# Channel mixing of the third layer placed inside its edge pass, two PSUM banks for slot sums and query products, later additions

## The diff under test

`edge_pass` gets a parameter `beside`, an object whose steps are issued by each engine at the end of each iteration, and the third layer gives it a `ChannelMix`: the key, value and gram products of one tile in each of iterations 1 to 25, the softmax of the gram in the iterations behind, and from iteration 39 on one tile in every three iterations through nine steps (query product, norm, two-layer perceptron, addition to `X`). The stages that did this after the pass are gone; the ring of the `ee` pass has 5 buffers instead of 6. For all four calls, the slot sums and the turned one-hots go to two alternating banks (`to_act`), the query products to two (`own_ps`), `topT_ps` and `back_ps` share one, `turn` runs five iterations ahead instead of three, `own` three instead of two, `keep` one later, and scaling, totals and additions one iteration later. ScalarE's order begins with `weigh`. Lines of context are left out:

```diff
-def edge_pass(nc, edge, table, kind, H, dv, row_width, per_target, scores, acc, const, name, ring, more=(), lent=None, tops=False):
+def edge_pass(nc, edge, table, kind, H, dv, row_width, per_target, scores, acc, const, name, ring, more=(), lent=None, lent_whole=None, lent_top=None, tops=False, beside=None):
...
-    HOTS, PARTS = 11, 7
+    HOTS, PARTS = 14, 8
...
-        top = sb("top", [128, 16, H])
...
-        upto, whole = sb("upto", [8, 2, BLOCK * NP]), sb("whole", [8, BLOCK * NP])
...
-        turn_ps = ps("turn_ps", [128, 4, 128]) if QW else None
-        own_ps = ps("own_ps", [128, 512]) if QW else None
-        part_ps, weight = ps("part_ps", [128, 512]), ps("weight", [128, SLOTS, 64])[:, :, 0:H]
-        topT_ps, back_ps = ps("topT_ps", [128, 512]), ps("back_ps", [128, 512])
+        to_act = [ps(f"to_act{n}", [128, 512]) for n in range(2)]
+        own_ps = [ps(f"own_ps{n}", [128, 512]) for n in range(2)] if QW else None
+        weight = ps("weight", [128, SLOTS, 64])[:, :, 0:H]
+        topT_ps = back_ps = ps("topT_ps", [128, 512])
...
+        def part_ps(g):
+            return to_act[(g + 1) % 2][0:NP, 0:VW]
...
+        def turn_ps(g):
+            return to_act[(g + 1) % 2][0:NP, D:512].rearrange("p (q n) -> p q n", q=2)[:, :, 0:NP]
...
             def _(sp):
+                if beside is not None:
+                    beside.sync(sp)
...
                 def turn(g):
...
-                    if g:
-                        pe.wait_ge(turned_sb, g)
+                    if g >= 2:
+                        pe.wait_ge(turned_sb, g - 1)
...
                 def own(g):
...
-                    if g:
-                        pe.wait_ge(own_used, g)
+                    if g >= 2:
+                        pe.wait_ge(own_used, g - 1)
...
                 def sum_slots(g):
...
-                    if g:
-                        pe.wait_ge(part_kept, g)
+                    if g >= 2:
+                        pe.wait_ge(part_kept, g - 1)
+                    if QW and g + 4 < G:
+                        pe.wait_ge(turned_sb, g + 5)
...
-                        ins = pe.matmul(part_ps[0:NP, 0:VW], const["eye"][0:NP, 0:NP], values(g)[:, s, :], start=(s == 0), stop=(s == SLOTS - 1))
+                        ins = pe.matmul(part_ps(g), const["eye"][0:NP, 0:NP], values(g)[:, s, :], start=(s == 0), stop=(s == SLOTS - 1))
...
                 def flip(b):
...
-                        pe.wait_ge(scanned, b)
+                        pe.wait_ge(gap_ready, b)
+                        pe.wait_ge(lowered, b)
...
                 def flip_back(b):
...
-                    if b:
-                        pe.wait_ge(lowered, b)
...
-                for i in range(-3, G + 7):
-                    if 0 <= i - 6 < G:
-                        total(i - 6)
-                    if QW and 0 <= i + 3 < G:
-                        turn(i + 3)
+                for i in range(-5, G + 8):
+                    if 0 <= i - 7 < G:
+                        total(i - 7)
...
-                    if QW and 0 <= i + 2 < G:
-                        own(i + 2)
+                    if QW and 0 <= i + 5 < G:
+                        turn(i + 5)
+                    if QW and 0 <= i + 3 < G:
+                        own(i + 3)
+                    if beside is not None:
+                        beside.tensor(pe, i)
...
                 def turned_copy(g):
...
+                    if 0 <= g - 6 < G:
+                        act.wait_ge(slot_summed, g - 5)
...
                 def keep(g):
...
+                    if QW and g + 6 < G:
+                        act.wait_ge(turned, g + 7)
...
-                    act.copy(part[0:NP, g % PARTS, 0:W].rearrange("p (h v) -> p h v", h=H)[:, :, 0:dv], part_ps[0:NP, 0:VW].rearrange("p (h v) -> p h v", h=H)).then_inc(part_kept, 1)
+                    act.copy(part[0:NP, g % PARTS, 0:W].rearrange("p (h v) -> p h v", h=H)[:, :, 0:dv], part_ps(g).rearrange("p (h v) -> p h v", h=H)).then_inc(part_kept, 1)
...
-                for i in range(-4, G + 7):
-                    if 0 <= i + 4 < G:
-                        one_hot(i + 4)
-                    if QW and 0 <= i + 3 < G:
-                        turned_copy(i + 3)
+                for i in range(-6, G + 8):
...
+                    if QW and 0 <= i + 4 < G:
+                        turned_copy(i + 4)
+                    if 0 <= i - 2 < G:
+                        keep(i - 2)
...
-                        if i == b * BLOCK + 4:
+                        if i == b * BLOCK + 5:
...
-                    if 0 <= i - 1 < G:
-                        keep(i - 1)
+                    if 0 <= i + 6 < G:
+                        one_hot(i + 6)
+                    if beside is not None:
+                        beside.scalar(act, i)
...
-                    carry = low[0:H, :] if b == 0 else upto[0:H, 1 - n, BLOCK * NP - 1:BLOCK * NP]
-                    dve.tensor_tensor_scan(upto[0:H, n, 0:m], fresh[0:H, n, 0:m], topT_ps[0:H, 0:m], carry, ALU.add, ALU.max)
-                    dve.drain()
+                    carry = low[0:H, :] if b == 0 else held[0:H, 1 - n:2 - n]
+                    dve.tensor_tensor_scan(upto[0:H, 0:m], fresh[0:H, n, 0:m], topT_ps[0:H, 0:m], carry, ALU.add, ALU.max)
+                    dve.drain()
+                    dve.tensor_copy(held[0:H, n:n + 1], upto[0:H, m - 1:m])
...
-                    dve.tensor_tensor_scan(whole[0:H, 0:m][:, ::-1], ending[0:H, n, 0:m][:, ::-1], upto[0:H, n, 0:m][:, ::-1], -FAR, ALU.add, ALU.max).then_inc(scanned, 1)
+                    dve.tensor_tensor_scan(whole[0:H, 0:m][:, ::-1], ending[0:H, n, 0:m][:, ::-1], upto[0:H, 0:m][:, ::-1], -FAR, ALU.add, ALU.max).then_inc(scanned, 1)
...
-                for i in range(-4, G + 7):
+                for i in range(-4, G + 8):
...
+                    for b in range(BLOCKS):
+                        if i == b * BLOCK + 5:
+                            fall_behind(b)
...
-                        add(i - 6)
+                        scale(i - 6)
+                    if 0 <= i - 7 < G:
+                        add(i - 7)
...
+                        if i == b * BLOCK + 6:
+                            lower(b)
...
-                        if i == b * BLOCK + 4:
-                            fall_behind(b)
-                        if i == b * BLOCK + 5:
-                            lower(b)
-                    if 0 <= i - 5 < G:
-                        scale(i - 5)
+                    if beside is not None:
+                        beside.vector(dve, i)
...
-            edge_pass(nc, edge, keys_values, "dot", 8, 32, 2 * D, Q_all, 32 ** -0.5, acc, const, "ae", ring=3, more=[spare], lent=X[0:8, 16:24, :].rearrange("p a f -> p (a f)"))
+            edge_pass(nc, edge, keys_values, "dot", 8, 32, 2 * D, Q_all, 32 ** -0.5, acc, const, "ae", ring=3, more=[spare], lent=X[0:8, 16:24, :].rearrange("p a f -> p (a f)"),
+                      lent_whole=flat(start.P2[0:8, :, :])[:, 0:BLOCK * NP], lent_top=X[:, 24, 0:128].rearrange("p (n h) -> p n h", h=8))
...
+class ChannelMix:
+    FIRST, SECOND, EACH, STAGES, EPS = 1, 39, 3, 9, 1e-5
...
+        self.a, self.b = k.ps("bank_a", [128, 512]), k.ps("bank_b", [128, 512])
...
+    def turns(self, i):
+        one = i - self.FIRST
+        middle = i - self.FIRST - T - 2
+        later = []
+        for s in range(self.STAGES - 1, -1, -1):
+            t, off = divmod(i - self.SECOND - s, self.EACH)
+            if off == 0 and 0 <= t < T:
+                later.append((s, t))
+        return one, middle, later
...
+    def tensor(self, pe, i):
+        const, XT, a, b = self.const, self.XT, self.a, self.b
+        ones = const["ones"][0:1, 0:NP]
...
+        if 0 <= one - 1 < T:
+            t = one - 1
+            pe.wait_ge(self.kv_kept, t + 1)
+            for m in range(2):
+                ins = pe.matmul(b[:, m * 128:(m + 1) * 128], self.kv[0:NP, t % 2, m * 128:(m + 1) * 128], self.kv[0:NP, t % 2, D + m * 128:D + (m + 1) * 128], start=False, stop=True, skip_group_check=True)
+            ins.then_inc(self.grammed, 1)
+        if 0 <= one < T:
+            t = one
+            if t == 0:
+                pe.wait_ge(self.loaded, self.LOADS)
+                pe.matmul(b[:, 0:D], const["zeros"][0:1, 0:128], const["zeros"][0:1, 0:D], start=True, stop=True)
+            else:
+                pe.wait_ge(self.kv_kept, t)
+            for q in range(2):
+                pe.matmul(a[0:NP, :], XT[:, q, self.tile(t)], self.wkv[:, q, :], start=(q == 0), stop=False)
+            pe.matmul(a[0:NP, :], ones, self.b_kv[:, :], start=False, stop=True).then_inc(self.kv_made, 1)
...
+        for s, t in later:
+            if s == 0:
+                if t == 0:
+                    pe.wait_ge(self.M_kept, 1)
+                elif t == 1:
+                    pe.wait_ge(self.x_kept, 1)
+                else:
+                    pe.wait_ge(self.nT_kept, t - 1)
...
+            if s == 4:
+                pe.wait_ge(self.n_kept, t + 1)
```

(140 more changed lines are left out.)

99 lines of the change are left out of this document (added).

## The program it belongs to

```python
x = x + _L2_gnn_ref(xn, edge_index, edge_attr_2, ...) + _L2_mix_ref(xn[None], ...)[0]

def _L2_gnn_ref(...):                                  # edge attention, "mix" pass
    messages = h_fwd[src] * direction[:, 0:1] + h_rev[src] * direction[:, 1:2]
    scores = leaky_relu(einsum('ef,hf->eh', messages, attn_forward[0]))
    exp_scores = exp(scores - scores.max(axis=0, keepdims=True))
    norm = exp_scores / (segment_sum(exp_scores, dst)[dst] + 1e-10)
    outs = [segment_sum(messages * norm[:, hd:hd + 1], dst) for hd in range(H)]

def _L2_mix_ref(...):                                  # channel mixing
    q, k, v = qkv[0], qkv[1], qkv[2]                   # x @ w_qkv + b_qkv, 4 heads of 64
    attn = softmax(einsum('bhnd,bhne->bhde', k * scale, v), axis=-1)
    x = x + einsum('bhde,bhne->bhnd', attn, q)
    h = _layernorm(x, norm_g, norm_b)
    return x + gelu(h @ w_fc1 + b_fc1) @ w_fc2 + b_fc2
```

## Baseline

| | before |
|---|---|
| time, median of 3 runs | 13106.81 us (13082.87 to 13126.57) |
| the profiled execution: time / span | 13103.97 us / 13101.7 us |
| mean granted clock of TensorE | 0.713 |
| PE (matmul) busy | 7610.7 us (58%) |
| DVE (VectorE) busy | 6123.9 us (47%) |
| POOL (GpSimd) busy | 6086.8 us (46%) |
| ACT (ScalarE) busy | 1878.9 us (14%) |

### Its profile

The page is one execution under the profiler, slowest core; times in us unless marked ns, Lnnn a source line. Parts: engine busy times, 40 slices in busy tenths (PEclk is TensorE's granted clock), DMA queues, the critical chain, the costliest instruction groups (busy, mean ns, idle before and its releaser), DMA issues. The chain is left out here.

```text
span 13101.7 us, 110130 instructions
## 1 busy us (share of the span) xinstructions
PE 7610.7 (58%) x30836; PEld 5934.3 (45%) x30836; DVE 6123.9 (47%) x16984; ACT 1878.9 (14%) x4737; POOL 6086.8 (46%) x6180
## 2 busy tenths in 40 slices
PE   4555464266765355595677573545564936666456
PEld 3333343255554355464566432433354835545334
DVE  6566655488885322222122244656531134444456
ACT  0112010011111111120122011111111201111001
POOL 1666556466661366405666406666401026666100
PEclk9566555577777555597788786777787967777777
DMA  1122122266673111103333502222503313335300
GB/s 47 57 61 61 35 81 63 70 183 184 183 176 63 11 8 8 13 8 90 91 92 91 58 11 47 47 47 46 32 8 102 110 56 96 95 95 91 37 4 22
DMA packets 453079, 878.39 MB, mean 67 GB/s; under 512 B 172337, under 2 KB 264849, under 8 KB 451735
## 3 DMA queue, kind: packets, MB, share of 16 engines
q0 software_dynamic: 277568, 621.62, 22.0%
q1 hardware_dynamic: 174926, 249.90, 5.9%
HBM read 815.00 MB, written 56.08 MB: 66 GB/s over the span
## 5 line engine op out<-in xcount | busy, mean ns | idle before, releaser
L573 POOL DMA_INDIRECT ee_rows<-e_table,net_mr_data x1000 | 1009.6, 1010 | 961.6 <-POOLq L1691 468.6
L573 POOL DMA_INDIRECT ge_rows<-g_table,net_mr_data x1000 | 966.8, 967 | 648.6 <-issue 285.7
L879 POOL DMA_INDIRECT ce_rows<-c_table,net_mr_data x1000 | 950.2, 950 | 497.1 <-issue 240.7
L402 POOL DMA_INDIRECT main_slots<-em_load,em_where x784 | 820.1, 1046 | 669.2 <-DVE em_where L376 421.4
L610 PE MATMUL ee_part_ps<-ee_message,net_eye 125*125 125x256 f32 x2000 | 574.5, 451 | 613.5 <-ACT ee_part L679 418.2
L573 POOL DMA_INDIRECT ae_rows<-a_table,net_mr_data x752 | 736.2, 979 | 408.9 <-issue 218.7
L573 POOL DMA_INDIRECT be_rows<-b_table,b_br_data x728 | 699.8, 961 | 421.7 <-issue 209.7
L610 PEld LDWEIGHTS ee_part_ps<-ee_message,net_eye 125*125 125x125 f32 x2000 | 450.8, 230 | 718.6 <-issue 630.8
L610 PE MATMUL ge_part_ps<-ge_rows,net_eye 125*125 125x256 f32 x2000 | 612.4, 473 | 243.2 <-ACT ge_part L679 236.3
L402 POOL DMA_INDIRECT gat_slots<-eg_load,eg_where x512 | 533.2, 1041 | 385.2 <-DVE eg_where L376 219.5
L902 PE MATMUL ce_part_ps<-ce_rows,net_eye 125*125 125x256 f32 x2000 | 553.6, 423 | 200.1 <-issue 101.7
(11 more groups left out here) (998 smaller groups left out, 17545.4 us busy)
## 6 DMA issues: line engine op xcount, KB each, us to landing
em_key_row<-main_keys SPq DMA_DIRECT2D x98, 512.0 KB
f_w<-in_L_ffn_W_dram SPq DMA_DIRECT2D x40, 1024.0 KB, 5.2
eg_key_row<-gat_keys SPq DMA_DIRECT2D x64, 512.0 KB
ce_rows<-c_table,net_mr_data POOLq DMA_INDIRECT x1000
ee_rows<-e_table,net_mr_data POOLq DMA_INDIRECT x1000
ge_rows<-g_table,net_mr_data POOLq DMA_INDIRECT x1000
main_slots<-em_load,em_where POOLq DMA_INDIRECT x784
ae_rows<-a_table,net_mr_data POOLq DMA_INDIRECT x752
```

Source lines behind the costliest of these rows:

```text
L402: pool.indirect_dma_start(edge["slots"], bass.IndirectOffsetOnAxis(ap=where[:, c:c + 1], axis=0), load[:, c, :], None).then_inc(scattered, 16)
L573: pool.indirect_dma_start(rows[n][:, s, :], None, table, bass.IndirectOffsetOnAxis(ap=data[:, g, s, 0:1].bitcast(I32), axis=0)).then_inc(g ...
L879: pool.indirect_dma_start(rows[:, g % RING, s, :], None, table, bass.IndirectOffsetOnAxis(ap=data[:, g, s, 0:1].bitcast(I32), axis=0)).the ...
```

## Measured

The edit saved 1.7% of the run time.

The changed kernel took 12880.01 us (median; 12853.0 to 12911.59), the kernel before 13108.17 us in the same comparison. The ratio is 0.9826 with a 95% interval of 0.9811 to 0.984: faster by 1.7%, 228 us. The prediction was 12735 us in a range of 12540 to 12920.

A forecast was written before the change was run, and what follows sets the result against it. The prediction saw 312 us of mixing alone on the path and no engine limiting ee by its summed work. Terms -312 + 50 - 60 - 30 - 20 = -372 took 13107 to 12735 us, range 12540 to 12920.

The forecast's parts named there:

- All of the mixing's 312 us leaves the path: Third layer, behind the ee pass: the mixing stages, standing alone for 312 us, leave the path entirely, -312 us.
- The mixing costs the pass 50 us: ee pass: carrying the mixing adds handshakes between stalling engines and shortens the ring by one buffer, allowed +50 us.
- its rival: ee pass: TensorE's stalls lengthen with instruction count, 2814 matmuls becoming 3746, stretching it by a third; about 13320 us; no chance stated.
- Double banks bring 60 us in ge, 30 in be and 20 in ae: The three other passes: two banks, with query products made further ahead, absorb waits; -60 ge, -30 be, -20 ae.
- The later additions bring nothing: Edge passes: later additions move work that was not waited for, counted as nothing.

## Looking back

### Why the direction was right and the gain too large

**The main cause.** The kernel is 228 us faster since the mixing's stages, which had stood alone for 312 us behind the third layer's edge pass, left the path, and since their work came back inside the pass at a price of 87 us (first gather to last addition: 1575.1 us before, 1662.3 after). The rest of the change is worth little: with the edge pass's banks and offsets changed alone the kernel took 13110 us against 13104 (ratio 1.0012, 0.9995 to 1.0028), and with the mixing moved alone 12907 us (ratio 0.9844), nearly all of the gain. Of the other 27 us, 24.7 are what the banks and offsets take off the loaded pass, as far as one profile of each shows.

**"All of the mixing's 312 us leaves the path": right.** From the pass's last addition to the next norm it was 341.7 us and is 32.9.

**"The mixing costs the pass 50 us": the right term, mis-sized, 87 us.** The prediction reasoned from busy time: TensorE would be busy 1002 of 1577 us, so there was room. It is busy 1127 of 1662, in good part since the mixing has 1416 matmul records inside the pass and not the 932 of its own stages. And busy time is not all that TensorE spends. It has spells in the passes with gathers, in which its instructions start one every 0.7 to 2.8 us though nothing is waited for ("issue" in the profile). With this idle time counted, TensorE's own time is 1268 of 1600 us with the banks and offsets changed and the mixing in its own stages (820 busy, 448 "issue"), and 1555 of 1662 in the changed kernel (1127 and 428). So there was much less room than the busy share says.

That instructions cost a pass time beyond their own work is shown by a run. With the mixing in its own stages and 725 matmuls of 1 row by 2 columns added to the pass, which nothing waits for, the pass grew by 83.5 us. The profile has them as 1450 records, and sixteen of these take 0.54 us in an ordinary stretch and 14 us in a spell. TensorE's own time became 1553 of 1683 us (956 busy, 597 "issue"). Of the 136 us of busy time that came, 74 are the small matmuls and 65 are slot sums that took longer, at a mean granted clock of 0.69 in place of 0.71, so idle time is not the whole of the cost either. In both kernels GpSimd then waited 311 us for a buffer of the pass, against 232 without mixing or small matmuls. This was the mechanism that the prediction gave as its rival, with a price of 526 us: it took the pass to stretch in proportion to TensorE's matmuls, but most of these run outside the spells. That the mixing's price arises the same way is likely and not shown: in the changed kernel the "issue" time did not grow (428 against 448 us), the busy time did, by 306 us.

The other candidates were small or absent. Taking away the mixing's table loads, 165 us of ScalarE, moved the pass by 2 us. A ring of 5 in place of 6 did not lengthen it. What the mixing alone costs depends on what it is added to: 62.7 us with the new banks and offsets (1599.6 to 1662.3, the ring going from 6 to 5 as well), 111.9 with the old ones (1575.1 to 1687.0, likewise), and 120.6 with the new ones and a ring of 5 in both (1584.1 to 1704.7), on a chip about 1% slower. The runs do not divide this between instructions, matmul time, work on VectorE and handshakes.

**"Double banks bring 60 us in ge, 30 in be and 20 in ae": wrong, the step that failed.** They brought 3.6, 3.7 and 2.4 us, no more than the same pass differs between kernels: be took 1070.9 us before and 1077.2 with the mixing moved alone, where its code is that of before. The prediction read 404 us of VectorE's waits for the query product as time on the path. They were slack: with the product made earlier the wait fell to 7.3 us, and VectorE waited 440.8 us for the slot totals instead, in a pass as long as before. The pace of ge is set by GpSimd. It was busy 967 of 1500 us, but its gathers take 0.95 us and follow 0.30 us apart, which is 1250 us for 1000; with 60 pauses of about 3 us, 176 us in all, that fills nearly all of the 1440 us between its first and its last gather. It had waited 12 us for a buffer in the whole pass, so no earlier product could help. The run in which an ordinary DMA issued by SyncE took the place of 125 of the 1000 gathers settles it: ge fell by 174.8 us, from 1517.9 us on the same chip, with the same instructions on TensorE and ScalarE and the same busy time on VectorE (699 us). be reads in the same way: its 728 gathers need 910 us, and with pauses of 137.3 us before (143.7 after) they fill the 1046 us of its gathers; GpSimd waited 3.3 us for a buffer there after the change. In ae the prediction went by VectorE's 1207 of 1498 us, but there too 1000 gathers run for 1456 us before and 1454 after. The profile has GpSimd waiting 99.0 us for buffers there, and 35.8 after the change, but its pauses that no engine ends grew from 101.3 to 173.7 us, so it stood still for 200.3 us before and 209.5 after, and nothing was won. Where a profile's row gives a gather 0.95 us, that is not its moving of data: the Trainium skill's page "Perfetto Trace Analysis", under "DMA Instruction — SWDGE (GPSIMD)", says that the end reported is that of the last processor writing descriptors. The trace agrees in that the median of a gather's row is 0.94 to 0.95 us in every pass, for table rows of 136 numbers as for those of 20.

**"The later additions bring nothing": not measured by themselves.** The whole new schedule, banks and offsets together, cost the ee pass 24.5 us when it ran without the mixing (1599.6 us) and saved 24.7 when it carried it (1662.3 against 1687.0). Which of its parts does either was not taken apart, and both differences are of one profile each.

**The sum.** The forecast was -312 + 50 - 60 - 30 - 20 = -372 us. By the passes of the profile it is -309 + 87 - 4 - 4 - 2 = -232, against the measured -228. Both errors went the same way, too much gain, and the range to 12920 was wide enough to hold 12880 all the same: with the banks at nothing the prediction's own terms give 12845, and with the price of 87 us 12882. That it held is no sign that the reasoning on the banks was right.

### What to carry to other kernels

A wait of hundreds of us in an engine's row is worth money only if the engine that sets the pace is not somewhere else: first find the engine whose own chain has no wait for others, counting the fixed distance between its instructions and its pauses to its busy time, and see what share of the stretch is left. GpSimd at 64% busy was full in ge. Work moved from a stage of its own into a pass that another engine paces can still win most of its time, here 309 us for a price of 87, but busy shares do not give the price: count the instructions that it adds to each engine, and the idle time in which that engine waits for nothing.

### What the runs showed of the hardware

- TensorE's slow spells. In the changed kernel's ee pass, between 8700 and 9000 us, they last 4 to 20 us and come every 25 to 45 us. In one of them twelve matmuls of one product, with nothing to wait for, take from 8718.7 to 8736.9 us, most of them starting 1.4 to 2.8 us apart; sixteen of like size just before them took 3.7 us. The distances between starts are close to multiples of 0.70 us, here (1.42, 1.41, 2.10, 1.42, 2.77) as among the small matmuls (0.71, 0.70, 1.40, 1.41). The spell begins after busy matmuls at a granted clock of 1.00 (2.4 GHz), and the clock is 0.50 (1.2 GHz) only in the stretches behind, so the drop follows the spell and does not begin it. The columns are the stretch and its length, the busy us (and count) of PE, PEld, DVE, ACT and POOL, the granted clock, the DMA share and GB/s:

```profile
8712.00:8718.00 6.00, 4.83 (x24) 3.88 (x24) 5.19 (x16) 3.21 (x7) 4.58 (x5) 1.00 0.22 49
8718.00:8724.00 6.00, 2.25 (x9) 1.36 (x8) 2.97 (x7) 0.12 (x1) 4.55 (x5) 1.00 0.26 59
8724.00:8730.00 6.00, 1.93 (x3) 0.57 (x2) 0.00 (x0) 3.06 (x6) 4.71 (x5) 0.50 0.25 58
```

  In the 312 us of the mixing's own stages before, with no gathers in flight, the profile has no "issue" wait of TensorE at all, and none in the last 857 us of that kernel, in which TensorE is busy 450 us. What holds TensorE's instructions back was not found. Queue q8, marked as one of instructions, moved 23 packets in the ee pass before, 34 after, 22 in the kernel with the edge pass alone and 34 with the small matmuls, so it goes with TensorE's instruction count. Late instructions behind the gathers' traffic would be a cause, but the trace does not bear it out: q8 has one packet between 8706 and 8708 us and the next between 8752 and 8754, none of them in the spell from 8718.7 to 8736.9, and from 8708.5 to 8752.5 us there are these queues alone:

```profile
q0 software_dynamic: 863, 1.88, 19.6%
q14 instruction: 3, 0.02, 0.2%
q1 hardware_dynamic: 16, 0.02, 0.2%
```

  Two of the three packets of q14, of 8 KB each, do fall into the spell; in the pass q14 moved 48 packets before and 49 with the small matmuls, so it does not go with TensorE's count. The Trainium skill's page "Runtime: NRT & Kernel Launch", under "Instruction fetch mechanics", says that instructions come in blocks of 16 KiB and that crossing a block's boundary is mostly hidden. The packets agree in size (0.56 MB in 34). That the 12 blocks more of the kernel with the small matmuls are what took its 83.5 us is not shown:

```profile
q8 instruction: 34, 0.56, 0.1%
```

- GpSimd's gathers have a pause of about 3 us, 61 in 1000 in ge, which no other engine ends. In the steady part of ge it stands before the first gather of every second group: 16 gathers apart with eight gathers a group, 14 apart with seven. So it goes with the groups and not with the number of gathers. Its cause was not found. In ae the pauses and the waits for buffers together are 200.3 us before and 209.5 after, though the part put down to buffers fell from 99.0 to 35.8.
- The first gather of the first pass, behind code that no kernel here changes, started anywhere between 2538.6 and 2586.0 us in six kernels whose untouched ce pass agrees within 4 us. One look at a kernel's whole time says little of effects below 50 us; a pass's length says more.
